# Low x on VectorE and the difference on GpSimd in a convolution kernel

**Profiler page.** One profiled execution on the slowest core, in us unless ns is written; L12 is line 12 of the kernel. 1 busy time (PEld: TensorE's weight loads), 2 busy tenths in 40 slices (PEclk: granted clock), 3 DMA queues, 4 the chain that ended last, 5 costly groups with the idle time before them and its releaser, 6 DMA issues. The chain is left out here.

```text
span 4959.2 us, 61263 instructions
## 1 busy us (share of the span) xinstructions
PE 4917.7 (99%) x21048; PEld 3975.2 (80%) x21048; DVE 4284.3 (86%) x3619; ACT 2633.8 (53%) x2481; POOL 2925.8 (59%) x1102
## 2 busy tenths in 40 slices
PE   8999999999999999999999999999999999999998
PEld 7788888888888888788888888888888888888886
DVE  6678888888888889999788888888888888888876
ACT  4455555555555555555555555555555555555553
POOL 3234444444444446777666766666666666666665
PEclk9999999999999999999999999999999999999999
DMA  4567766666666666777688888888888888888864
GB/s 132 155 167 192 187 178 161 168 159 164 159 165 160 164 158 176 186 188 186 186 258 252 259 259 260 258 255 259 259 259 253 260 259 258 253 260 260 256 172 128
DMA packets 675192, 1032.47 MB, mean 208 GB/s; under 512 B 206906, under 2 KB 272442, under 8 KB 674874
## 3 DMA queue, kind: packets, MB, share of 16 engines
q1 hardware_dynamic: 674034, 1028.41, 73.6%
q10 hardware_dynamic: 840, 0.07, 0.0%
HBM read 546.32 MB, written 403.88 MB: 192 GB/s over the span
## 5 line engine op out<-in xcount | busy, mean ns | idle before, releaser
L588 POOL TENSOR_TENSOR xl_a<-xt_a,xh_a 128x1024 fp32r<-128x1024 f32 x584 | 1420.8, 2433 | 1986.3 <-ACT xh_a L660 1979.0
L756 PE MATMUL P<-hh_a,w2hn 128*128 128x512 f32 x3456 | 1370.2, 396 | 6.4 <-ACT P L677 3.8
L756 PE MATMUL P<-xh_a,w1hn 128*128 128x512 f32 x3456 | 1365.6, 395 | 9.6 <-ACT P L668 5.4
L760 PE MATMUL P<-hh_a,w2ln 128*128 128x512 f32 x3456 | 1371.4, 397 | 0.0
L758 PE MATMUL P<-xl_a,w1hn 128*128 128x512 f32 x3456 | 1368.1, 396 | 0.0
L758 PE MATMUL P<-hl_a,w2hn 128*128 128x512 f32 x3456 | 1366.8, 395 | 0.0
L760 PE MATMUL P<-xh_a,w1ln 128*128 128x512 f32 x3456 | 1364.4, 395 | 0.0
L947 DVE TENSOR_TENSOR diff_a<-yt_a 128x1024 f32<-128x1024 f32 x584 | 1317.6, 2256 | 5.2
L677 ACT ACTIVATE P<-P,bias,keep 128x1024 f32<-128x1024 f32 x576 | 678.0, 1177 | 1179.4 <-PE P L760 1179.4
L668 ACT ACTIVATE P<-P,bias,keep 128x1024 f32<-128x1024 f32 x576 | 677.4, 1176 | 1078.6 <-PE P L760 1052.3
L598 POOL TENSOR_TENSOR ot_a<-yt_a,rt_a 128x1024 f32<-128x1024 f32 x365 | 1198.1, 3283 | 18.8 <-DVE yt_a L939 17.9
(11 more groups left out here) (118 smaller groups left out, 1678.6 us busy)
## 6 DMA issues: line engine op xcount, KB each, us to landing
xt_a<-in_x SPq DMA_DIRECT2D x1168, 192.0 KB, 3.4
out<-ot_a SPq DMA_DIRECT2D x730, 192.0 KB, 2.8
fy_a<-y_scratch SPq DMA_DIRECT2D x96, 1024.0 KB, 5.9
out<-fy_a SPq DMA_DIRECT2D x96, 1024.0 KB, 5.4
y_scratch<-yt_a SPq DMA_DIRECT2D x438, 192.0 KB, 2.7
xt_a<-in_x SPq DMA_DIRECT2D x1168, 64.0 KB, 3.1
rt_a<-rr_scratch SPq DMA_DIRECT2D x365, 192.0 KB, 3.4
hh_a<-hh_a SPq DMA_DIRECT2D x576, 66.0 KB, 2.4
```

Of the source, the lines that this page charges most:

```text
L588: nc.gpsimd.tensor_tensor(out=data(xl, s % 2), in0=xt[:, s % XR, :, :], in1=data(xh, s % 2).bitcast(F32), op=ALU.subtract).then_inc(x_spli ...
L756: nc.tensor.matmul(out, wh[:, k, :], high[:, slot, at:at + W], start=False, stop=False, skip_group_check=True)
L760: last = nc.tensor.matmul(out, wl[:, k, :], high[:, slot, at:at + W], start=False, stop=(k == 2), skip_group_check=True)
```

**Starting point.**

- time, median of 3 runs (range): 4962.04 us (4960.58 to 4964.9)
- the profiled execution: its time, its span: 4960.96 us, 4959.2 us
- granted TensorE clock: 0.997
- TensorE matmuls, busy: 4917.7 us (99%)
- VectorE, busy: 4284.3 us (86%)
- GpSimd, busy: 2925.8 us (59%)
- ScalarE, busy: 2633.8 us (53%)
- low x on GpSimd (L588): 584 passes, 2433 ns each
- difference on VectorE (L947): 584 passes, 2256 ns each

**Task.**

```python
def _L0_conv_ref(x, w1, b1, w2, b2):         # x: 16 images, 16 channels, 512x512, float32
    out = relu(_conv2d_same(x, w1, b1))      # 3x3, 16 -> 16 channels
    return _conv2d_same(out, w2, b2) + x     # y

def _L1_conv_ref(x):                         # x is y here
    x_left = jnp.pad(x[..., :W - 1], ((0, 0), (0, 0), (0, 0), (1, 0)))
    xc = x - x_left                          # the difference
    In_max = jnp.abs(xc).max()               # over all 16 images
    x1 = part_quant1(xc, In_max, BIT, en=1)
    ...                                      # 8x8 blocks of image 0: a least-squares fit, kept or not
    return rr + x_left                       # rr, from image 0, is added to every image
```

**Change tried.** GpSimd makes the difference, five steps behind the first convolution, instead of low x. VectorE makes low x for the next step between y and the maximum, instead of the difference at the head of its loop. The maximum, the guess and what hangs on them come one step later, y waits until the difference that read its buffer is made, and the difference waits for the maximum that read its buffer.

```diff
     @block.gpsimd
     def _(pool):
-        def low(s):
-            pool.wait_ge(x_high, s + 1)
-            nc.gpsimd.tensor_tensor(out=data(xl, s % 2), in0=xt[:, s % XR, :, :], in1=data(xh, s % 2).bitcast(F32),
-                                    op=ALU.subtract).then_inc(x_split, 1)
+        def diff_of(u):
+            i, d = u.s % YR, u.s % DR
+            pool.wait_ge(y_done, u.s + 1)
+            if u.s >= DR:
+                pool.wait_ge(y_max, u.s - DR + 1)
+            if 0 <= u.s - DR < TILES:
+                pool.wait_ge(d_stored[d], 16 * d_rows(u.s - DR, d))
+            nc.gpsimd.tensor_tensor(out=diff[:, d, :, :], in0=yt[:, i, :, 1:W + 1], in1=yt[:, i, :, 0:W],
+                                    op=ALU.subtract).then_inc(y_diff, 1)
...
-            low(0)
...
-            for t in range(N + LAG + 1):
-                if t + 1 < N:
-                    low(t + 1)
-                if flag is None and t == GUESS + LAG + 2:
+            for t in range(N + LAG + 2):
+                u = t - LAG - 2
+                if u >= 0:
+                    diff_of(STEPS[u])
+                if flag is None and t == GUESS + LAG + 3:
                     pool.wait_ge(guess_part, 1)
...
     def _(dve):
...
         def y_of(u):
...
+            if v >= 0:
+                dve.wait_ge(y_diff, v + 1)
...
-        def diff_of(u):
...
+        def low_x(s):
+            dve.wait_ge(x_high, s + 1)
+            nc.vector.tensor_tensor(out=data(xl, s % 2), in0=xt[:, s % XR, :, :], in1=data(xh, s % 2).bitcast(F32),
+                                    op=ALU.subtract).then_inc(x_split, 1)
...
-                for c, kind, q in SETS[0:2]:
-                    weights(c, kind, q)
+                weights(*SETS[0])
+                dve.wait_ge(edges, 1)
+                low_x(0)
+                weights(*SETS[1])
...
-            for t in range(N + LAG + 2):
-                u = t - LAG - 2
-                if u >= 0:
-                    diff_of(STEPS[u])
+            for t in range(N + LAG + 3):
+                u = t - LAG - 3
                 if 1 <= t <= N:
                     low(t - 1)
                 if 0 <= t - LAG - 1 < N:
                     y_of(STEPS[t - LAG - 1])
+                if t + 1 < N:
+                    low_x(t + 1)
                 if u >= 0:
                     max_of(STEPS[u])
...
-                if flag is None and t == GUESS + LAG + 5:
+                if flag is None and t == GUESS + LAG + 6:
```

More of the change, by code:

```diff
@@ L644, in _ @@
                 u = t - LAG - 1
-                if u >= HELD * TILES:
+                if HELD * TILES <= u < N:
                     result(STEPS[u])
@@ L1013, in _ @@
             dve.wait_ge(parts_set, 1)
-            dve.wait_ge(edges, 1)
             if flag is not None:
+                dve.wait_ge(edges, 1)
+                low_x(0)
                 scales_of(p, nc, sc_link, sc, p.amax[:, :])
                 nc.vector.memset(part[:, 3:4], 0.0).then_inc(scaled, 1)
-            for t in range(N + LAG + 2):
-                u = t - LAG - 2
-                if u >= 0:
-                    diff_of(STEPS[u])
+            for t in range(N + LAG + 3):
+                u = t - LAG - 3
                 if 1 <= t <= N:
```

**Effect.** The edit hardly moved the run time (+0.43%).

The changed kernel takes 4983.42 us (median of 5 runs, 4982.03 to 4985.64) against 4961.19 us for the kernel before in the same comparison: a ratio of 1.0043, 95% interval 1.0032 to 1.0054. It is slower by 0.4%, clear of the noise. The profiled execution's span is 4980.3 us.

A forecast was written before the change was run, and what follows sets the result against it. The prediction took TensorE to bound the kernel, with the steady state unchanged. Its sum was 4962 - 5.5 (start) + 1.5 (tail) = 4958 us, range 4950 to 4968.

The forecast's parts named there:

- over 4 us of slack: Steady state: low x would end near 3005.3, the next first convolution starts at 3009.82; 584 steps stay at TensorE's pace.
- The rival: VectorE's 8x8-block work: low x queues behind it and GpSimd's products, 0.6 us on some 32 chunks, about 4977 us; slower 0.11.
- VectorE's pass had been waiting for GpSimd: Rows at the end: VectorE's difference ends about 1.1 us after GpSimd's sum, so the pass is short and mostly waits.
- the ends: Start and tail of the kernel: the only places where time moves, about 5 to 6 us gained and some 1.5 us lost.
- The start: TensorE's 10.3 us of waits for low x and 4.2 us missing between 100 and 300 us: about 5 to 6 us back.
- The end: Tail: the last difference follows GpSimd's last sum, a pass of 2.4 us, of which some 1.5 us add to the time.

**Why the prediction was wrong.**

The forecast was 4958 us, within 4950 to 4968, with a time within 0.2% of the old one the likeliest; the kernel takes 4983.42 us instead of 4961.19.

**The step that failed: "That is over 4 us of slack, so the steady state stays as it is, 584 steps at TensorE's pace".** The slack is the time from the end of low x to the first convolution that reads it. It was read from a step at 3000 us, where VectorE's extra work on chunks of 8x8 blocks is long over, and carried to all steps. So the sum put the middle of the kernel at nothing. It held from 500 to 1000 and from 2500 to 4500 us, with the same matmul records before and after. It failed between 1860 and 2400 us, where GpSimd's sums (the blocks' result plus y) and VectorE's work on 8x8 blocks overlap. VectorE was already busy for 474 of 500 us there before the change, about 8.0 us a step against TensorE's 8.39, and TensorE already had 2.6 us of gaps; the trace of the kernel before shows that. After the change VectorE needed 8.63 us a step, TensorE waited for low x ten times (18.7 us), ran slower at a lower granted clock after gaps, and fell 117 matmuls behind, 27.3 us.

**The main cause** is not that low x is a longer pass on VectorE (it is shorter there than the difference was, 1428 against 1651 ns), nor its place behind y. It is that GpSimd's sum, difference and products now run at other times and meet VectorE's chunk operations, which wait for the end of the GpSimd pass that is running. In that stretch operations of 16 columns went from 0.175 us to a mean of 0.6 and 0.74, the scaling of the error from 0.39 to 1.86, the error itself from 1.23 to 2.79 us. Before, GpSimd's idle time there ended with ScalarE's rounding of x (130.1 us of it, before low x); now it ends with VectorE's y (113.6 us, before the sum), and the difference follows the sum into VectorE's chunk operations. With GpSimd's difference cut to 8 columns in that stretch alone, and VectorE's work untouched, the kernel took 4951.84 us: all of the loss gone, and 3.3 us more, because waits that VectorE had before the change went too. With all work done and only GpSimd's two products of a chunk held back until VectorE's small operations were over, it took 4967.8 us: those operations were back at 0.175 us, and VectorE's work was 8.39 us a step. With low x moved ahead of y, TensorE's wait for low x fell from 23.2 to 3.7 us and the kernel took 4997.52 us.

**The rival** (low x behind chunk work and GpSimd's products, 0.6 us on each of 32 chunks, 4977 us) named the right place; a slower kernel had a chance of 0.11. Its distribution was wrong: the chunks before step 219 cost TensorE nothing (the same matmul records from 500 to 1860 us before and after), those after it over 3 us each (27.3 us over some 8 chunks). That its 4977 us is near the measured time is in part luck.

**Right in kind: VectorE's pass had been waiting for GpSimd.** It was nearly half of the pass and not most of it: the difference took 2256 ns in the mean and 1198 at the least. After the change, in the middle of the kernel, low x takes 1.22 us directly behind y and GpSimd's sum waits instead. The error was to count such waits for the swapped pass only, and not for VectorE's other operations, which meet GpSimd's passes at their new times.

**Right: the ends, one of them undersized.** The start gained 7.5 us against 5.5 forecast. The 4.2 us gap behind GpSimd's reduction of the guess over partitions is gone, as foreseen, and with it the slower matmuls that followed it, which the forecast did not count: 5.8 us together. The wait of the first convolution fell from 6.1 to 4.4 us. The end lost 1.4 us against 1.5.

**What to carry to other kernels.**

When passes are swapped between VectorE and GpSimd, the question is not only what each costs but when GpSimd's passes will now run, and which VectorE operations they meet: here an operation on 16 columns paid as much as one on 1024 (about 1.6 us each). Check the slack in the stretch where the engine is fullest, not in a typical step. A wait named by the profile says which operand came last, and moving that operand forward may only change the name.

**What the runs showed of the hardware.**

- A VectorE operation on 16 columns with two inputs in SBUF, 0.17 us alone, took 1.81 us when it began 0.18 us after a GpSimd pass of 1.96 us; of a chain of them two paid in a row, one for each of two GpSimd passes (1.81 and 1.88 us), and the next took 0.17 us.
- A reduction on VectorE did not pay: 1.20 to 1.24 us in all 584 passes of the maximum.
- After 4.95 us without a matmul, TensorE's granted clock was 0.50 (the 1.2 GHz level) from 2145 to 2149 us; each matmul then took 0.43 us from start to start instead of 0.23.
- GpSimd's reduction over partitions came after 6.1 us of idle "issue" time and was followed by 7.3 us more, for 0.38 us recorded; low x behind it in line started 7.9 us after its input was ready.
